# Next batch's loads and first Q and K projections inside layer 1's block, and layer 0's V projection from three rounded products

## The edit

1. A new set of functions does the first Q and K projections: `first_projections_pe`, `_act` and `_pool`, with `load_weights` and `load_context`. They are called once in the first block, for batch 0, and once at the end of layer 1's block, for the batch that follows. The arrays of context and latents get the first batch once more behind the last, so the fourth round projects batch 0 again, into tiles that nobody reads.
2. In layer 1's block SP issues the two weight quarters early, the context as soon as the last running maximum has read the mask (`s_red`), the latents after the last "X" product, and Wv after the last output product.
3. The order of the pieces becomes K0, K1, K2, K3, K over the latents, Q. The high parts and rests, the bias and the last row of queries now lie in one tile `proj`, which layer 1 uses for its own keys and queries.
4. Semaphores of one layer are cleared by SP inside the other layer's block (53 in layer 0, 72 in layer 1); the loop's end has neither clears nor its second barrier. Behind the loop 98 are cleared.
5. V comes from three rounded products. At the start of layer 0, ACT rounds the four pieces of Wv and DVE forms the rests; for each of the 17 tiles ACT rounds the tile's tokens, POOL forms the rest, and PE waits for it. Two token buffers (`tok`) alternate: ACT writes tile t once PE has done V tile t - 2.
6. SP, not ACT, issues the loads of the mask, its column and the bias, ahead of the rest of Wq and Wk. DVE writes a mask row behind each of the first four V tiles instead of ahead of all. Weights are stored so that a quarter is one run of 2 KB for each partition.

```diff
+def first_projections_pe(pe, keep, sem, psR):
+    s_m, s_val = sem("l0_m_full"), sem("l0_val")
+    for i, item in enumerate(FIRST):
+        if i >= NR:
+            pe.wait_ge(s_val, i + 1 - NR)
...
+        for ko in range(KO):
+            mm = pe.matmul(psR[:, i % NR, 0:hi - lo], w[:, weight_slot(0), ko * P:(ko + 1) * P], keep["hT"][:, ko, lo:hi],
+                           start=(ko == 0), stop=(ko == KO - 1))
+        mm.then_inc(s_m, 1)
...
 def layer0_attention
...
-        sp.dma_start(wq[:, :, 0:P], ios["wq0"][:, :, 0:P]).then_inc(s_wq0, 16)
-        sp.dma_start(hT[:, :, S:N0], ios["xT"][b]).then_inc(s_x, 16)
-        sp.dma_start(wk[:, :, 0:P], ios["wk0"][:, :, 0:P]).then_inc(s_wk0, 16)
-        for i in range(4):
-            sp.dma_start(hT[:, :, PR0[i]:PR0[i + 1]], ios["ctxT"][b, :, :, PR0[i]:PR0[i + 1]]).then_inc(s_h[i], 16)
-        sp.dma_start(wv[:, :, :], ios["wv0"]).then_inc(s_wv, 16)
...
+            elif item[0] == "V":
+                t = item[1]
+                r = rows(t, N0)
+                pool.wait_ge(s_thi, t + 1)
+                pool.tensor_tensor(tok[:, t % 2, 1, :, 0:r], hT[:, :, t * P:t * P + r], tok[:, t % 2, 0, :, 0:r].bitcast(F32),
+                                   ALU.subtract).then_inc(s_tlo, 1)
...
+                if t == 0:
+                    act.wait_ge(s_wv, 16)
+                    for ko in range(KO):
+                        act.activation(wvs[:, 0, ko, :], wv[:, ko, :], ACT.Copy).then_inc(s_whi, 1)
+                if t >= 2:
+                    act.wait_ge(s_v, t - 1)
+                act.activation(tok[:, t % 2, 0, :, 0:r], hT[:, :, t * P:t * P + r], ACT.Copy).then_inc(s_thi, 1)
...
+                pe.wait_ge(s_tlo, t + 1)
                 for ko in range(KO):
-                    mm = pe.matmul(psB[0:r, t % 4, :], hT[:, ko, t * P:t * P + r], wv[:, ko, :],
-                                   start=(ko == 0), stop=(ko == KO - 1))
+                    for a, c in SPLIT:
+                        mm = pe.matmul(psB[0:r, t % 4, :], tok[:, t % 2, a, ko, 0:r], wvs[:, c, ko, :],
+                                       start=(ko == 0 and a == c), stop=(ko == KO - 1 and (a, c) == SPLIT[-1]))
                 mm.then_inc(s_v, 1)
...
 def layer1_attention
...
+        sp.wait_ge(s_red, len(aa))
+        load_context(sp, ios["ctxT"][1:B + 1][b], keep, [sem(f"l0_ctx_in{i}") for i in range(4)])
+        sp.wait_ge(s_m, m_uses[("X", KO - 1)])
+        sp.dma_start(keep["hT"][:, :, S:N0], ios["xT"][1:B + 1][b]).then_inc(sem("l0_x_in"), 16)
+        sp.wait_ge(s_o, QT)
+        sp.dma_start(wo[:, :, :], ios["wv0"]).then_inc(sem("l0_wv_in"), 16)
...
             pool.tensor_tensor(rstd[:, q:q + 1], rstd[:, q:q + 1], mhalf[:, :], ALU.pow).then_inc(s_rstd, 1)
+            first_projections_pool(pool, keep, sem, q)
+        for i in range(QT, len(FIRST)):
+            first_projections_pool(pool, keep, sem, i)
...
+        first_projections_act(act, keep, sem, psR)
...
+        first_projections_pe(pe, keep, sem, psR)
...
-            for s in sems.values():
-                nc.sync.sem_clear(s)
-            nc.all_engine_barrier()
+
+        for s in used_by("l0_", "l1_"):
+            nc.sync.sem_clear(s)
```

More of the change, by code:

```diff
@@ L32 @@
 NF = FF // P
-FIRST_CHUNKS = (4, 0, 1, 2, 3)
+FIRST_CHUNKS = (0, 1, 2, 3, 4)
 BIG = 1e30
@@ L62 @@
 LOWEST = -3e38
+L1_SEMAPHORES = ["wo_in", "maskN_in", "bc_in", "stack_ones", "stack_zeros", "m_full", "a_full", "a_reduced",
+                 "nmax", "max_hi", "max_hilo", "b_full", "masked", "exp", "pv", "maskP_bounded", "maskP_hi",
+                 "maskP_lo", "copied", "masked_by_pool", "zeros", "sums", "max_plus_hi", "osb", "rsum", "att",
+                 "max_rows", "var", "rstd", "minus_half", "o_full", "y", "norm", "out"]
+L1_SEMAPHORES += [f"k_in{i}" for i in range(2)]
+L1_SEMAPHORES += [f"q_in{i}" for i in range(SLOTS)]
+L1_SEMAPHORES += [f"maskT_in{i}" for i in range(T1)]
 RANK = {"PE": "YMaXABWO", "DVE": "NDZTR", "ACT": "JESCP", "POOL": "G"}
@@ L276, in narrow_weights, with weight_slot, projected, part @@
 def narrow_weights(tile):
-    return tile[:, :, 0:P], tile[:, :, P:2 * P]
-def layer0_attention(nc, ctx, ios, b, keep, sem):
+    return [tile[:, i, :].rearrange("p (k n) -> p k n", k=KO) for i in (3, 0)]
+def weight_slot(g):
+    return (g + 3) % 4
+def projected(keep):
+    tile, at = keep["proj"], [0]
+    def part(n):
+        at[0] += n
+        return tile[:, at[0] - n:at[0]]
+    khl, qhl = (part(2 * n).rearrange("p (a n) -> p a n", a=2) for n in (N0, L))
+    val = part(1024).bitcast(F32).rearrange("p (a n) -> p a n", a=2)
+    return khl, qhl, val, part(L), part(D).bitcast(F32)
@@ new lines, in first_projections_act @@
+def first_projections_act(act, keep, sem, psR):
+    s_m, s_val, s_split = sem("l0_m_full"), sem("l0_val"), sem("l0_split")
+    khl, qhl, val, _, _ = projected(keep)
+    for i, item in enumerate(FIRST):
+        q = item[0] == "Q"
+        act.wait_ge(s_m, i + 1)
+        if i >= 2:
+            act.wait_ge(s_split, i - 1)
+        lo = 0 if q else PR0[item[2]]
+        n_w = L if q else PR0[item[2] + 1] - lo
+        bias, scale = keep["bqs0" if q else "bk0"][:, 0:1], 1.0 / D0 if q else 1.0
+        act.activation((qhl if q else khl)[:, 0, lo:lo + n_w], psR[:, i % NR, 0:n_w], ACT.Identity, bias=bias, scale=scale)
+        act.activation(val[:, (i + 1) % 2, 0:n_w], psR[:, i % NR, 0:n_w], ACT.Identity, bias=bias, scale=scale)\
+           .then_inc(s_val, 1)
@@ L398, in _ @@
         pool.memset(mz[:, :, :, 0:96].bitcast(F32), 0.0).then_inc(s_zero, 1)
-        for item in plan:
+        for item in rest:
             if item[0] in "QK":
@@ L424, in _ @@
     def _(act):
[L425 to L430, removed]
+        for item in rest:
             if item[0] in "QK":
                 n, g, q = kq[item], item[1], item[0] == "Q"
-                if n == 1:
-                    act.wait_ge(s_bqs, 1)
                 psM = psR[:, ring[item] % NR, :]
@@ L1305, in sem, with used_by @@
         return sems[name]
+    def used_by(*layers):
+        return [s for name, s in sems.items() if name.startswith(layers)]
+    for name in L1_SEMAPHORES:
+        sem("l1_" + name)
     with ExitStack() as outer:
```

161 lines of the change are left out of this document (110 added, 51 removed).

## The computation

```
# layer 0: 512 latents x attend to [ctx (1601 rows); latents], 16 heads of 32
h = concatenate([ctx, x], axis=1)                     # 2113 rows of 512
q = x @ q_w + q_b                                     # (512, 512)
kv = (h @ kv_w + kv_b).reshape(b, n, 16, 32, 2)
kmat, v = kv[..., 0], kv[..., 1]
attn = softmax(where(mask, q @ kmat^T / 32, -inf))
out = rmsnorm(attn @ v @ out_w + out_b + x) -> mlp(512, 2048, 512) + x
# layer 1: 32 query heads of 16 on 8 key heads, mask (512, 1601) added to the scores
out = layernorm(softmax(q1 @ k1^T / 4 + mask) @ v1 @ Wo + bo + out)
```

## Where the time went without the edit

| what | us |
|---|---|
| median of three runs | 4086.52 |
| lowest and highest | 4084.28, 4091.81 |
| the profiled execution, its own time | 4077.36 |
| span of the profile, first to last instruction | 4075.7 |

### Profiler output for the unedited kernel

One profiled execution on the slowest core, in us unless ns is written; L12 is line 12 of the kernel. 1 busy time (PEld: TensorE's weight loads), 2 busy tenths in 40 slices (PEclk: granted clock), 3 DMA queues, 4 the chain that ended last, 5 costly groups with the idle time before them and its releaser, 6 DMA issues. The chain is left out here.

```text
span 4075.7 us, 55973 instructions
## 1 busy us (share of the span) xinstructions
PE 3798.1 (93%) x18688; PEld 1913.5 (47%) x18688; DVE 2551.6 (63%) x6969; ACT 2209.4 (54%) x2592; POOL 1920.0 (47%) x940
## 2 busy tenths in 40 slices
PE   8999899997899989999789998999978999899997
PEld 4444664443444466444344446644424444664442
DVE  3556458885356645888535665588853566558885
ACT  0556228885055623888505561388850556238885
POOL 0667126554066712655406671265640667126554
PEclk9999989999999998999999999899989999989999
DMA  4222331110422243111042214311104222331110
GB/s 122 43 46 46 142 83 21 23 20 11 122 43 47 44 144 81 21 23 19 11 122 43 50 41 144 81 22 23 19 12 121 43 46 45 144 81 21 23 19 11
DMA packets 103874, 226.61 MB, mean 56 GB/s; under 512 B 23364, under 2 KB 44612, under 8 KB 94856
## 3 DMA queue, kind: packets, MB, share of 16 engines
q1 hardware_dynamic: 99144, 217.47, 21.9%
q10 hardware_dynamic: 4416, 5.30, 0.5%
HBM read 117.13 MB, written 4.19 MB: 30 GB/s over the span
## 5 line engine op out<-in xcount | busy, mean ns | idle before, releaser
L1155 DVE CUSTOM_DVE_ANT_0 tile_b<-l_psR,hT 128x400 f32<-128x400 f32 (+1 forms) x2048 | 1070.8, 571 | 286.6 <-PE l_psR L1229 277.8
L1092 POOL TENSOR_TENSOR l_pt<-l_pt,l_maskT 128x1024 f32<-128x1024 f32 (+1 forms) x384 | 913.2, 2391 | 601.6 <-ACT l_pt L1114 601.6
L504 DVE TENSOR_REDUCE l_acc<-l_psR 128x1 f32<-128x424 f32 (+1 forms) x1280 | 704.0, 590 | 386.7 <-PE l_psR L584 378.6
L476 ACT ACTIVATE l_pt<-l_psB 128x1024 f32<-128x1024 f32 (+1 forms) x576 | 554.0, 976 | 250.0 <-PE l_psB L606 187.4
L1229 PE MATMUL l_psR<-split_w,qst 64*128 64x400 f32 (+1 forms) x2048 | 554.7, 448 | 29.4 <-PEq L1342 12.6
L1128 ACT ACTIVATE l_pt<-l_pt 128x1024 f32<-128x1024 f32 (+1 forms) x512 | 533.5, 1056 | 49.5 <-POOL l_pt L1092 47.7
L1229 PEld LDWEIGHTS l_psR<-split_w,qst 64*128 64x128 f32 x2048 | 264.1, 191 | 505.1 <-DVE l_acc L1155 366.9
L1272 PE MATMUL l_psO<-l_pt,V 128*32 128x512 f32 (+1 forms) x3328 | 475.0, 604 | 8.2 <-ACT l_pt L1128 7.0
L584 PE MATMUL l_psR<-l_kst,l_qst 128*128 128x424 f32 (+1 forms) x1280 | 469.7, 411 | 13.0 <-DVE l_acc L504 8.5
L1255 PE MATMUL l_psB<-qst,split_w 64*128 64x512 f32 (+1 forms) x1664 | 407.1, 419 | 6.0 <-ACT l_pt L1122 2.7
L1122 ACT ACTIVATE l_pt<-l_psB 128x1024 f32<-128x1024 f32 x320 | 327.8, 1024 | 133.7 <-PE l_psB L1259 126.8
(11 more groups left out here) (143 smaller groups left out, 4429.9 us busy)
## 6 DMA issues: line engine op xcount, KB each, us to landing
l_kst<-l_khl SPq DMA_DIRECT2D x192, 264.1 KB, 3.8
mid_w<-in_w SPq DMA_DIRECT2D x128, 256.0 KB, 3.8
split_w<-k SPq DMA_DIRECT2D x192, 100.1 KB, 4.0
hT<-in_maskN SPq DMA_DIRECT2D x16, 800.5 KB, 10.9
l_qst<-l_qhl SPq DMA_DIRECT2D x192, 64.0 KB, 2.0
qst<-q SPq DMA_DIRECT2D x384, 32.0 KB
hT<-in_ctxT SPq DMA_DIRECT2D x12, 800.0 KB, 11.7
tile_c<-in_wo SPq DMA_DIRECT2D x8, 1024.0 KB, 5.9
```

The source lines that it names most:

```text
L476: act.activation(pt[0:r, n % NPT0, 0:w], psB[0:r, 2 * (n % 2):2 * (n % 2) + 2, :].rearrange("p a n -> p (a n)")[:, 0:w], ACT.Exp).then_inc ...
L504: dve.tensor_reduce(acc[:, h % 2, qt, c:c + 1], psR[:, ring[item] % NR, 0:w], AX.X, ALU.max).then_inc(s_red, 1)
L1092: pool.tensor_tensor(probabilities(n, r), probabilities(n, r), mask_of(t, r), ALU.add).then_inc(s_padd, 1)
L1155: dve.tensor_tensor_reduce(junk[:, n % 2, 0:hi - lo], bank(at)[:, 0:hi - lo], maskN[:, qt, lo:hi], 1.0, -3e38, ALU.add, ALU.max, acc[:, p ...
```

## Timing with the edit

The kernel now needs 2.8% less time.

The changed kernel takes 3971.7 us, the median of four runs (3970.6 to 3973.6), against 4085.4 us before (four runs, 4083.5 to 4091.8): ratio 0.9724, 95% interval 0.9709 to 0.9739. Forecast were 3985 us, between 3967 and 4010. The profiled execution took 3973.6 us with a span of 3972.2.

The account below looks back on a forecast made before the run. PE was taken as the bound, busy 93% of the span, with idling at changes of batch. Terms -32 - 78.6 + 4.4 + 4.7 = -101.5 us gave span 3974, median 3985, range 3967 to 4010.

Parts of the forecast that it names:

- V net, -32: V phase, four batches: three rounded products save 11.1 us each, slow clock after PE's pause costs 3.1 each; -32 us.
- The change of batch, -78.6: Last output product to first V tile, three changes: 29.5 us in place of 54.8, 54.2 and 58.1; -78.6 us.
- First batch: Program start: V of batch 0 begins at 41 instead of 36.6 us; +4.4 us, +8 at the other end.
- end, +4.7: Program end: needless projection of batch 0, branch and 98 clears take 27 us instead of 22.3; +4.7 us.
- From M to the output: From M, the small product behind the last V tile, to the last output product; the forecast named no change.
- From span to median: Last step of the sum: the median lies 10.8 us above the profiled span, before and after; 3974 becomes 3985.
- POOL's pace: Rival, V phase: token rests of 2.4 us keep a tile near 3.43, V's 44 us are lost, 4029; chance 0.12.
- The projections lie beside the norm: Change of batch; the rival denied it: latents late or PE held, 8 us lost each, +24, 4009; chance 0.08.
- The clock didn't hold over the shorter pause: Rival, V phase: the clock holds over PE's shorter idle time, -12 us, 3973; chance 0.05.
- The chain for the slower case: V tiles, ACT over POOL to PE: a rest of about 6 us gives 154 us above forecast, 4139; chance 0.03.
- a branch longer than 4 us: Sign of being wrong, at the branch back between batches; PE's sequencer stood 3.6 us on it before.
- the rule that the forecast took from the Trainium skill: V's start: VectorE with two SBUF inputs and GpSimd exclude each other, so DVE's rests of Wv could hold the first token rest.

Follow-up runs that it names:

- e10: Changed kernel with six spare float32 products on PE at the start of layer 0's block, result not used; 3979.4 us.
- e4: Changed kernel with 122 clears of a spare semaphore behind the stores of each round; 3976.6 us.
- e12: The kernel before once more, unchanged, for a second trace; 4088.1 us, one run.
- e7: e5 with spare float32 products on PE, three behind Q in layer 1's block and one at layer 0's start; 3962.9 us.
- e8: Changed kernel with POOL forming each token rest of the V projection twice; 3984.9 us.
- e3: Changed kernel with the first Q and K projections issued at the start of layer 0's block, loads still early; 4005.9 us.
- e5: Changed kernel with ACT rounding token tile 0 ahead of the four pieces of Wv; 3957.3 us, ratio to before 0.9682.
- e11: Changed kernel with two useless roundings on ACT ahead of the four pieces of Wv, as a delay; 3972.1 us.

## Afterwards

### Why the prediction held, point by point

The mechanism held. That the sum on the profile came out at -103.5 for -101.5 is in part luck: the terms that the forecast named came to -110.5, and +7.0 that it didn't name stood against them.

- *V net, -32:* measured -35.8. Products 10.9 a batch for 11.1 (e10 against before), clock 2.0 for 3.1. Taking 0 for DVE's mask rows was right, but by luck of order, which the forecast didn't work out: in all 16 cases POOL's rest starts 0.01 to 0.35 us ahead of the mask row and takes 1.19 or 1.20, and DVE pays, with 1.96 to 2.30. The 1.6 that the forecast took for a mask row was the mean of a row of four, one of which had itself waited for POOL (2.32); alone one took 1.38 in the trace of before. DVE is not late for anybody there.
- *The change of batch, -78.6:* measured -83.0. K and Q 17.6 us as forecast; POOL's last rest 20.3 us behind the output product for 20.5; from there to ACT's start 3.35 for 4.4 (in e4, from the end of the clears to ACT's first instruction at 1019.96, it is 3.6; the kernel before has a second barrier there); V 4.3 later for 4.6. The context and the latents were in time, the latents 5.2 us after issue where the forecast had 11.8.
- *First batch, +4.4, and end, +4.7:* measured +4.2 and +4.1.
- *From M to the output, not named, so 0:* measured +7.0, with 150 us at 1.2 GHz in place of 130.
- *From span to median:* this is the step that failed, though the range covered it, and the 13 us between 3985 and 3971.7 are 2 from the sum and 11 from here. The forecast gave the changed kernel the 10.8 us that lay between the span and the median of before. 1.7 of these are the distance between an execution's time and its span, which the changed kernel has too (1.4). The rest belonged to the one execution that was profiled: 7.5 of the 10.7 us between the two traces of before lie at the changes of batch, where the latents arrived later (e12). The change hides that transfer, and the changed kernel's median lies 0.5 below its profiled span. That the distance went because the transfer is hidden is likely, but argued: in e4, which hides it too, the median lies 5.0 above the profiled span, in e7 3.2 below.

The rivals: POOL's pace would have needed token rests of 2.4 us; they took 1.19, and even twice that costs 13 us, not 44 (e8). The projections lie beside the norm; where they don't, a change of batch costs 16.6 us more, and the median is 34 us higher (e3). The clock didn't hold over the shorter pause, but its fall cost less than forecast. The chain for the slower case decides from a rest of 4.5 us, nearly four times the one measured.

Of the signs of being wrong, one came true by the letter: a branch longer than 4 us. On PE's sequencer it took 4.14, 4.37 and 4.28 us at the three changes. The first of them:

```profile
L1471 PEldq COMPARE_BRANCH  x1: 4138/4138/4138, 1017.9 to 1017.9; - x1
```

It costs nothing here, since it ends at 1022.1 and PE then still waits for POOL's first token rest, until 1024.98.

On the rests of Wv, the rule that the forecast took from the Trainium skill, "SBUF — State Buffer", section Who interferes with whom, is borne out where the trace of before had no row for it: a VectorE instruction with two inputs in SBUF contends with a GpSimd one that reads SBUF, and the one that comes first goes through. In the changed kernel the rests of Wv come first and take 2.49, and the token rest that meets the last of them takes 1.46 us instead of 1.19; in e5 the token rest comes first and takes 1.18, and the rests of Wv take 4.07.

### What to carry to other kernels

A median's distance to the profiled run is no constant that a changed kernel inherits: a second trace of the same kernel shows which exposed transfer or wait makes it, and whether the change hides that. Work on a queue that is idle beside other work is worth only what sticks out: 122 clears cost 7.8 us bare and 1.9 beside the projections, so gains of two parts of one change don't add up. Order a chain of roundings and rests by what the first product needs first.

### What the runs showed of the hardware

- One load of 1 MB, the same instruction in the same place, took 7.3 and 12.3 us from issue to landing in two executions of the kernel before, 6.7 to 12.3 over their six changes of batch, and 5.2 us at the first change of the changed one, where no other load is issued for 4 us behind it.
- The same PE instructions took 890.7 to 896.8 us for a batch, up to 4.1 us apart within one kernel (e7), with 27 to 41 us of granted clock 0.50 in them, in e5 alike in all four batches. A delay of 1.3 us at each change was offset by fewer slow stretches (e11: +3.9 us at the changes, -4.0 from M on).
- Of a GpSimd and a VectorE instruction that met here, the later one paid: a mask row 0.01 us behind a token rest took 2.30 us, alone 1.38; Wv's four rests took 4.07 for 2.49; a token rest behind one of them 1.46 for 1.19.
